# Decoder layer on one core: another order of work in the loop over sequences, and the queries' rotation products made by VectorE

## What was changed

Every engine's list of pieces for a step is put in a new order. The steps begin at -2. Step j now holds all of the latent attention of sequence j but its first two parts of queries and its first scores, which stand in step j - 1 (as the latents do), and all but the first pieces of the cross-attention of sequence j - 2. Only the projection is left for step j + 1. The latents of sequence j + 1 are used up by TensorE before the second values of sequence j, as before.

ScalarE copies only columns 64 to 127 of each head of the queries. VectorE makes both products of columns 0 to 63, straight from `qb`, behind ScalarE's copy; GpSimd keeps the addition. Two waits are new: ScalarE's copies of the latents wait for the last scores of the sequence before, and `xat_max` waits for the transposes of the part that used its buffer before.

In the diff, TensorE's and VectorE's orders are shown in part.

```diff
         def pipeline(eng, step):
 
-            for j in range(-1, LOOP_FROM):
+            for j in range(-2, LOOP_FROM):
                 step(j)
             with eng.Fori(LOOP_FROM, B - 2) as j:
...
-            load_xT(0)
             pipeline(sp, step)
...
             def mla_query_T(i, n):
-                have(pe, g_rp, i, 2 * NCA, 2 * n + 2)
+                have(pe, g_rp, i, NCA, n + 1)
                 for j in range(HC):
                     last = pe.transpose(qb[:, j * 128:(j + 1) * 128], Qs[:, j, :], ident[:])
                 last.then_inc(p_qT, 1)
...
+                if there(j - 1): mla_project(j - 1)
...
-                if there(j - 1): mla_values(j - 1, 1)
...
+                if there(j + 1): mla_latents(j + 1)
+                if there(j - 2): xat_scores(j - 2, 5)
+                if there(j - 2): xat_probs_T(j - 2, 2)
+                if there(j - 1): xat_x_T(j - 1)
+                if there(j): mla_query_T(j, 3)
+                if there(j): mla_probs_T(j, 1)
+                if phase_b_begins(j): route(0)
+                if there(j - 2): xat_values(j - 2, 1)
+                if there(j - 1): xat_qkv(j - 1)
+                if there(j - 2): xat_scores(j - 2, 6)
+                if there(j - 2): xat_probs_T(j - 2, 3)
+                if there(j): mla_scores(j, 3)
+                if there(j): mla_values(j, 1)
+                if there(j + 1): mla_latents_T(j + 1)
...
+                if there(j): mla_values(j, 2)
+                if there(j): mla_probs_T(j, 3)
+                if there(j + 1): mla_query_T(j + 1, 0)
...
             def mla_latents_take(i):
                 have(act, p_aT, i, 1, 1)
+                freed(act, p_s, i, NCA, NCA)
                 act.activation(qAh[:], qb[:, 0:128], ACT.Copy).then_inc(a_aT, 1)
                 act.activation(qBs[:], qb[:, 128:256], ACT.Copy).then_inc(a_aT, 1)
                 act.activation(KT[:], qb[:, 256:384], ACT.Copy).then_inc(a_aT, 1)
 
             def mla_query_take(i, n):
                 have(act, p_q, i, NCA, n + 1)
-                act.activation(Qs[:].rearrange("p h c -> p (h c)"), qb[:], ACT.Copy).then_inc(a_q, 1)
+                act.activation(Qs[:, :, DR:128], qb[:].rearrange("p (h c) -> p h c", h=HC)[:, :, DR:128], ACT.Copy).then_inc(a_q, 1)
 
...
-            def mla_rotate_sine(i, n):
+            def mla_rotate_parts(i, n):
                 have(dve, a_q, i, NCA, n + 1)
                 if n > 0:
-                    have(dve, g_rp, i, 2 * NCA, 2 * n)
+                    have(dve, g_rp, i, NCA, n)
                 else:
-                    freed(dve, g_rp, i, 2 * NCA, 2 * NCA)
+                    freed(dve, g_rp, i, NCA, NCA)
+                pe_part = qb[:].rearrange("p (h c) -> p h c", h=HC)[:, :, 0:DR]
                 dve.tensor_tensor(rsin[:].rearrange("p h (a c) -> p h a c", a=2),
-                                  Qs[:, :, 0:DR].rearrange("p h (a c) -> p h a c", a=2)[:, :, ::-1, :],
+                                  pe_part.rearrange("p h (a c) -> p h a c", a=2)[:, :, ::-1, :],
                                   sine[:].rearrange("p (a c) -> p a c", a=2).unsqueeze(1).to_broadcast([128, HC, 2, DR // 2]),
                                   ALU.mult).then_inc(v_rp, 1)
+                dve.tensor_tensor(rcos[:], pe_part, cosine[:].unsqueeze(1).to_broadcast([128, HC, DR]), ALU.mult)\
+                   .then_inc(v_rp, 1)
 
             def mla_query_T_take(i, n):
...
+                if n >= NPX:
+                    have(dve, q_pT, i, NCX, n - NPX + 1)
+                else:
+                    freed(dve, q_pT, i, NCX, n - NPX + 1 + NCX)
...
+                if there(j - 2): xat_max(j - 2, 5)
+                if there(j - 1): xat_split_x(j - 1)
+                if there(j): mla_max(j, 2)
+                if there(j): mla_query_T_take(j, 3)
+                if there(j - 2): xat_max(j - 2, 6)
+                for e in early_expert(j, 1): expert(0, e)
+                if there(j): mla_out_norm(j, 1)
+                if there(j + 1): mla_latents_lo(j + 1)
+                if there(j): mla_max(j, 3)
+                if there(j - 1): xat_keys(j - 1, 0)
+                if there(j - 1): xat_keys(j - 1, 1)
+                if there(j + 1): mla_rotate_parts(j + 1, 0)
+                if there(j - 2): xat_max(j - 2, 7)
+                if there(j): mla_out_norm(j, 2)
...
             def mla_rotate(i, n):
-                have(gp, a_q, i, NCA, n + 1)
-                gp.tensor_tensor(rcos[:], Qs[:, :, 0:DR], cosine[:].unsqueeze(1).to_broadcast([128, HC, DR]), ALU.mult)\
-                  .then_inc(g_rp, 1)
-                have(gp, g_rp, i, 2 * NCA, 2 * n + 1)
-                have(gp, v_rp, i, NCA, n + 1)
+                have(gp, v_rp, i, 2 * NCA, 2 * n + 2)
+                if n > 0:
+                    have(gp, p_qT, i, NCA, n)
+                else:
+                    freed(gp, p_qT, i, NCA, NCA)
...
...
```

More of the change, by code:

```diff
@@ L686, in step @@
             def step(j):
-                if there(j - 3): xat_probs_T(j - 3, 4)
-                if there(j): mla_latents_T(j)
-                if there(j - 1): mla_values(j - 1, 1)
-                if there(j - 2): xat_keys_T(j - 2)
                 for e in early_expert(j, 0): expert(0, e)
[L694 to L713, removed]
+                if there(j - 1): mla_project(j - 1)
+                if there(j - 2): xat_scores(j - 2, 3)
                 if there(j - 3): xat_probs_T(j - 3, 7)
+                if there(j): mla_query(j, 2)
@@ L715, in step @@
                 if there(j - 3): xat_values(j - 3, 6)
-                if there(j - 1): mla_out_T(j - 1, 3)
+                if there(j - 3): xat_values(j - 3, 7)
+                if there(j): mla_scores(j, 1)
                 if there(j): mla_probs_T(j, 0)
[L718 to L721, removed]
+                if there(j - 3): xat_unfold(j - 3)
@@ L722, in step @@
+                if there(j - 2): xat_scores(j - 2, 4)
                 if there(j - 2): xat_probs_T(j - 2, 0)
[L723 to L726, removed]
+                if there(j): mla_query_T(j, 2)
                 if there(j): mla_values(j, 0)
-                if there(j): mla_scores(j, 1)
-                if phase_b_begins(j): route(0)
@@ L730, in step @@
                 if there(j - 3): xat_out_T(j - 3)
                 if there(j - 2): xat_probs_T(j - 2, 1)
-                if there(j - 2): xat_scores(j - 2, 4)
+                if there(j): mla_query(j, 3)
                 if there(j): mla_out_T(j, 0)
-                if there(j): mla_query_T(j, 2)
-                if there(j - 2): xat_values(j - 2, 0)
-                if there(j + 1): mla_latents(j + 1)
-                if there(j - 3): xat_project(j - 3)
-                for e in early_expert(j, 1): expert(0, e)
@@ L739, in step @@
[L739 to L743, removed]
-                for e in early_expert(j, 2): expert(0, e)
[L745 to L748, removed]
+                if there(j): mla_scores(j, 2)
@@ new lines, in step @@
+                if there(j - 3): xat_project(j - 3)
+                if phase_b_begins(j): prepare_T(0)
+                if there(j + 1): mla_latents(j + 1)
[5 more added lines that the diff above has]
+                if phase_b_begins(j): route(0)
+                if there(j - 2): xat_values(j - 2, 0)
@@ new lines, in step @@
+                if there(j - 2): xat_values(j - 2, 1)
[4 more added lines that the diff above has]
+                if there(j): mla_values(j, 1)
+                for e in early_expert(j, 1): expert(0, e)
+                if there(j + 1): mla_latents_T(j + 1)
+                if there(j - 2): xat_values(j - 2, 2)
+                if there(j - 2): xat_values(j - 2, 3)
@@ new lines, in step @@
+                if there(j - 2): xat_scores(j - 2, 7)
+                if there(j): mla_out_T(j, 1)
+                if there(j - 2): xat_probs_T(j - 2, 4)
+                if there(j - 1): xat_keys_T(j - 1)
+                if there(j + 1): mla_query(j + 1, 0)
+                if there(j): mla_probs_T(j, 2)
+                if there(j - 2): xat_probs_T(j - 2, 5)
+                if there(j - 1): xat_queries_T(j - 1, 0)
+                if there(j): mla_values(j, 2)
+                if there(j): mla_probs_T(j, 3)
@@ new lines, in step @@
+                if there(j + 1): mla_query_T(j + 1, 0)
+                for e in early_expert(j, 2): expert(0, e)
+                if there(j - 2): xat_values(j - 2, 4)
+                if there(j - 1): xat_queries_T(j - 1, 1)
+                if there(j): mla_out_T(j, 2)
+                if there(j - 1): xat_scores(j - 1, 0)
+                if there(j + 1): mla_query(j + 1, 1)
+                if there(j - 2): xat_probs_T(j - 2, 6)
+                if there(j): mla_values(j, 3)
+                if there(j - 1): xat_scores(j - 1, 1)
@@ L749, in step @@
+                if there(j + 1): mla_scores(j + 1, 0)
+                if there(j): mla_out_T(j, 3)
+                if there(j + 1): mla_query_T(j + 1, 1)
```

(150 more changed lines are left out.)

## The computation

```python
def mla(x):                              # 16 heads, per sequence
    q = rmsnorm(x @ wq_a, q_a_ln_w) @ wq_b       # [.., 16, 128 + 64]
    q_nope, q_pe = split(q, 128)
    compressed_kv, k_pe = split(x @ wkv_a, 64)
    k_nope, v = split(rmsnorm(compressed_kv, kv_a_ln_w) @ wkv_b, 128)
    q_pe, k_pe = rope(q_pe), rope(k_pe)          # x * cos + rot * sin
    p = softmax(causal((concat(q_nope, q_pe) . concat(k_nope, k_pe)) * 192 ** -0.5))
    return (p @ v) @ wo
x = layernorm(x + mla(x))
x = layernorm(x + cross_attention(x, ctx_2048, masks))   # 32 heads of 8, 8 groups of keys
x = layernorm(x + experts(x))            # relu(x @ w_fc) ** 2 @ w_proj, top 2 of 8
```

## The kernel as it stood

| | before |
|---|---|
| median of 3 runs | 905.04 us |
| profiled execution: its own time, its span | 904.64 us, 902.8 us |
| busy share TensorE (matmul), VectorE, ScalarE, GpSimd | 89%, 73%, 51%, 55% |
| starts of the residual's load in the 10 looped steps | 199.0 to 528.3 us |
| granted TensorE clock over the span | 0.96 |

### Profiler output for the unedited kernel

One profiled execution on the slowest core, in us unless ns is written; L12 is line 12 of the kernel. 1 busy time (PEld: TensorE's weight loads), 2 busy tenths in 40 slices (PEclk: granted clock), 3 DMA queues, 4 the chain that ended last, 5 costly groups with the idle time before them and its releaser, 6 DMA issues.

```text
span 902.8 us, 18463 instructions
## 1 busy us (share of the span) xinstructions
PE 799.1 (89%) x5968; PEld 675.8 (75%) x5968; DVE 655.5 (73%) x1441; ACT 456.7 (51%) x946; POOL 500.5 (55%) x648
## 2 busy tenths in 40 slices
PE   3677899999999999999999999999888769999995
PEld 3456787787878877878788787887666558989885
DVE  1325688888888898898987988987566545584854
ACT  0414356556565565565655656556544424344432
POOL 0025658758667577585775776756455524344432
PEclk9859999999999999999999999999897869999999
DMA  8230000000000000000000000001000001010000
GB/s 317 95 152 7 13 19 8 7 25 18 7 18 17 12 18 6 24 12 12 18 12 18 18 6 15 18 8 38 1 30 1 7 7 47 1 33 13 1 25 24
DMA packets 25069, 25.48 MB, mean 28 GB/s; under 512 B 4928, under 2 KB 24128, under 8 KB 24384
## 3 DMA queue, kind: packets, MB, share of 16 engines
q1 hardware_dynamic: 25024, 24.91, 8.3%
HBM read 20.71 MB, written 4.19 MB: 28 GB/s over the span
## 4 chain that ended last, share of the span: by engine, by line
PE 49%; DVE 27%; issue 12%; POOL 6%; ACT 3%; DMA 1%; DVEq 1%; POOLq 0%; SPq 0%; ACTq 0%
PE ob L513 10%; PE qb L513 8%; PE sa L513 8%; DVE Px L1182 3%; PE ob L577 3%; PE sa L556 3%; DVE Pa L1109 2%; PE sx L647 2%; PE xo L657 2%; PE ob L584 2%; PE qb L545 2%; DVE QT L1104 2%; PE sx L637 2%; PE sa L563 2%; DVE mxx L1185 2%
## 5 line engine op out<-in xcount | busy, mean ns | idle before, releaser
L1436 POOL TENSOR_TENSOR Px<-Px,mxx 128x512 f32<-128x512 f32 x128 | 134.1, 1053 | 35.3 <-DVE mxx L1185 35.3
L1517 POOL TENSOR_TENSOR hsq<-hr 128x512 f32<-128x512 f32 x64 | 70.8, 1106 | 116.8 <-ACT hr L1021 116.7
L1421 POOL TENSOR_TENSOR rcos<-Qs,cosine 128x256 f32<-128x256 f32 x64 | 52.2, 815 | 106.0 <-ACT Qs L875 105.9
L929 ACT ACTIVATE PTx<-sx 128x512 f32<-128x512 f32 x128 | 75.8, 592 | 64.2 <-PE sx L647 55.0
L1182 DVE TENSOR_TENSOR Px<-sx,comb 128x512 f32<-128x512 f32 x128 | 87.2, 681 | 20.2 <-PE sx L637 20.2
L1430 POOL TENSOR_TENSOR Pa<-Pa,mxa 128x512 f32<-128x512 f32 x64 | 68.5, 1070 | 53.4 <-DVE mxa L1116 53.2
L921 ACT ACTIVATE Px<-Px 128x512 f32<-128x512 f32 x128 | 80.2, 627 | 35.3 <-POOL Px L1436 34.9
L1185 DVE TENSOR_REDUCE mxx<-Px 128x4 f32<-128x512 f32 x128 | 87.9, 686 | 4.4
L1021 ACT ACTIVATE hr<-sa 128x512 f32<-128x512 f32 x64 | 38.2, 597 | 102.8 <-PE sa L513 98.5
L556 PE MATMUL sa<-KT,QT 128*128 128x128 f32 x512 | 73.3, 287 | 16.2 <-DVE QT L1104 16.2
L1359 DVE TENSOR_TENSOR h2l<-hsq,h2h 128x512 fp32r<-128x512 f32 x64 | 50.0, 800 | 51.0 <-POOL hsq L1517 50.7
(11 more groups left out here) (203 smaller groups left out, 2279.3 us busy)
## 6 DMA issues: line engine op xcount, KB each, us to landing
stage<-in_wqnT SPq DMA_DIRECT2D x1, 2048.0 KB, 11.0
stage<-in_wo SPq DMA_DIRECT2D x1, 2048.0 KB, 13.3
xT<-in_xT SPq DMA_DIRECT2D x16, 128.0 KB, 2.8
stage<-in_wfc SPq DMA_DIRECT2D x1, 2048.0 KB, 7.8
stage<-in_wpj SPq DMA_DIRECT2D x1, 2048.0 KB, 13.4
x_res<-in_x SPq DMA_DIRECT2D x16, 128.0 KB, 2.0
ctxT<-in_ctxT SPq DMA_DIRECT2D x16, 128.0 KB, 2.5
x_hbm<-x SPq DMA_DIRECT2D x16, 128.0 KB, 1.7
```

What stands on the lines that cost most here:

```text
L929: act.activation(PTx[:, n % 2, :], sx[1][:], ACT.Copy).then_inc(b_pT, 1)
L1436: gp.tensor_tensor(scores, scores, mxx[:, n, :].unsqueeze(2).to_broadcast([128, HC, 128]), ALU.subtract)\
L1517: gp.tensor_tensor(hsq[:, m, :], hr[:, m, :], hr[:, m, :], ALU.mult).then_inc(f_q, 1)
```

## Timing with the edit

Faster: a run takes 3.7% less time than it did.

The kernel after takes 871.1 us (median of 4 runs, 868.76 to 875.67) beside 905.26 us of the kernel before on the same chip: ratio 0.9632, interval 0.9587 to 0.9677.

A forecast was written before the change was run, and what follows sets the result against it. The prediction took TensorE to bound the loop, with only its idle time to be won. About 14 steps at 0.8 to 1 us, ends counted zero, gave 905 - 12 = 893 us, range 879 to 909.

The forecast's parts named there:

- The new order wins half to two thirds of TensorE's waits: In the looped steps, the new order removes 0.8 to 1 us of TensorE's idle time a step, 11 to 14 us overall.
- Only the idle time of 1.6 us a step can be won: In a looped step of 36.6 us, a new order can win only TensorE's 1.6 us of idle time.
- the matmuls' term: On TensorE in the loop, the matmuls take 35 us of a 36.6 us step, and the change leaves them as they are.
- The rotation costs little by itself: Rotation of the queries: VectorE about 0.25 us more a step, GpSimd 4 x 0.779 us less, ScalarE's half copy about 0.385 us.
- VectorE, at 88%, has room: In the loop, VectorE, busy 123.00 us in 140, can still take the rotation's about 0.25 us more a step.
- The ends: First scores a step earlier, last latent attention sooner: some us more, or taken back if the experts' early parts collide; counted zero.
- The strongest way to the other side: Second values wait behind the next latents' norm, 1.10 us more in each of 14 steps: about 920 us; slower had 0.21.

## Afterwards

### Why the prediction was wrong: it took a half to two thirds of the idle time shown, and the change gave more than all of it

The forecast was 893 us, by 12 us of TensorE's waits in the loop; the kernel took 871.1 us. The main cause of the outcome is the loop, which gave 30 of the 35 us between the two profiled executions (539.2 to 509.0 us for 15 steps), and there it is the new order together with the new rotation: the order alone took 893.8 us, the rotation alone 899.9 us, and both 871.1 us. The two alone are worth 10 and 4 us, together 34. In the 15 steps of the loop the order alone won 5.5 us, the rotation alone 2.6 us, and both 30.2 us.

- **The new order wins half to two thirds of TensorE's waits: the waits went, but the order alone didn't do it.** With both parts of the change the idle time shown for it fell from 1.5 to 0.2 us of a step, more than was forecast. With the new order alone it was still 1.45 us, at other places: 1.04 and 0.41 us ahead of two transposes of the queries. In the kernel after no wait was left for the transposed queries (1.10 us before) or the normalised outputs (0.43 us).
- **Only the idle time of 1.6 us a step can be won, as the matmuls take the other 35 us: wrong.** All of that idle time would be 22 us over 14 steps, and the loop gave 30. The step fell by 2.2 us, from 36.6 to 34.4 us. Busy time holds gaps and short waits that the modelled ends cover. A part of the cross-attention values costs 0.36 us alone and 0.57 us for two back to back, and the new order has three such pairs in a step. With another piece put between the two of each pair the kernel took 882.4 us, of which a part is a new wait of 0.21 us a step behind them. Mis-sized was the matmuls' term: busy time a step went from 35.0 us (133.84 of 140 x 36.6) to 34.1 us (138.76 of 140 x 34.4).
- **The rotation costs little by itself: wrong in the new order, where it is worth 23 us** (893.8 to 871.1 us). The sum compared durations only: 0.85 us in place of 0.785 us on VectorE, and less for a GpSimd that has time. It left out two things. First, GpSimd's product (0.72 us) isn't hidden behind VectorE's, where GpSimd comes late from the subtraction of a maximum; TensorE then waited 1.04 and 0.41 us a step for the addition, with the order alone. Second, VectorE's product out of SBUF isn't a longer piece of work but a held one, which stands still beside GpSimd's instructions: the forecast read the mean of 785 ns, but among the 64 of the kernel before the shortest took 415 ns and the longest 1195 ns. With only the sine product moved to PSUM, in the new order, the kernel took 884.8 us: 9 us come from that, and the other 13.7 us from moving the cosine product off GpSimd to VectorE and halving ScalarE's copy, which no run parted from each other. Moving the product off GpSimd is worth nothing while VectorE reads SBUF: with both products there the kernel took 893.9 us, as with the order alone.
- **VectorE, at 88%, has room: wrong for the new step.** With both products on VectorE but out of SBUF, 1.5 us more of VectorE's time a step went with a step 1.5 us longer. In the kernel after VectorE is busy 93% and waits for another engine for 9.3 us in 280. It and TensorE bound the loop together: a longer list on either, the parted pairs or the held products, made the step longer. The last 7% are hardly a reserve: of 20.6 us in 280 in which it isn't busy, 9.3 us are those waits, and for the other 11.3 us the profile shows no wait.
- **The ends were counted as zero.** The tail, from the last addition of the residual on, is 270.5 and 270.4 us, so there it was right. The start gave 5.0 us: the first addition starts at 93.1 us before and at 88.1 us after, at 90.5 us with the order alone and at 89.3 us with the rotation alone.
- **The strongest way to the other side, a new wait of TensorE behind the next latents, didn't come.** No wait is shown before the second values or the transposes of the latents; the one wait of TensorE in the step shown is 0.20 us.

Our reading is that the errors have one root: the forecast took each wait as a thing by itself. When one copy of the transposed queries was moved forward in VectorE's old list and nothing else, its wait fell from 1.10 to 0.20 us, waits of 0.48, 0.24 and 0.16 us (0.59 less 0.43) came up elsewhere, and the kernel took 910.9 us, beside 903.9 us before. A fixed list serves several chains at once. The new rotation took 0.72 us a part off GpSimd's list and the held products off VectorE's, and only with that did the new order leave TensorE almost no wait.

What stays open is how the 0.9 us a step by which busy TensorE time fell divides. With the order alone it fell from 35.0 to 34.6 us, about what three pairs save (3 x 0.15 us). With the rotation added, under the same list of TensorE, it fell to 34.1 us. As the list is the same, we take these 0.5 us for waits too short to show; one is seen, the two transposes ahead of those of the queries, with 0.50 us from start to start in place of 0.28 us and no wait in the profile. How much of the 13.7 us is ScalarE's shorter copy wasn't tried.

### What to carry to other kernels

Where several engines work through fixed lists and feed each other, as here, an order and the length of a piece may not be priced apart (10 and 4 us alone, 34 together): test a new order together with the change that takes work off the engine which comes late, and expect one moved piece to move the wait. Ahead of a forecast, read from start to start what a piece costs alone and beside its like, since busy time hides it, and read the shortest and the longest time of an instruction beside its mean: 0.42 and 1.2 us for the same shape meant here that GpSimd held VectorE up, and reading one operand from PSUM ended it.

### What the runs showed of the hardware

VectorE's products of two operands in SBUF took between 411 and 1203 ns with the new order alone, and with one operand in PSUM between 412 and 425 ns, in all 64 instances of the kernel after. Forms of the tile, in ns min/median/max, from the order alone:

```profile
L1088 DVE TENSOR_TENSOR rsin<-Qs,sine x64: 411/426/1203, 50.4 to 601.0; 128x256 f32<-128x256 f32 x64
L1417 POOL TENSOR_TENSOR rcos<-Qs,cosine x64: 721/732/974, 50.4 to 602.3; 128x256 f32<-128x256 f32 x64
```

and from the kernel after:

```profile
L1089 DVE TENSOR_TENSOR rsin<-qb,sine x64: 412/417/425, 50.2 to 574.9; 128x256 f32<-128x256 f32 x64
```

With the order alone 31 of the 64 took more than 0.45 us. All 31 began while a GpSimd instruction ran, and none of the other 33 did. With both products on VectorE out of SBUF, a long one began at 418.95 us and ended at 420.21 us, 0.27 us behind a GpSimd instruction that ran from 418.79 to 419.94 us. In the kernel after, a product out of PSUM begins beside the same kind of GpSimd instruction and isn't held:

```profile
421.48 1.14 POOL L1435 TENSOR_TENSOR Px<-Px,mxx 128x512 f32<-128x512 f32 x1 [2.32 <-DVE mxx L1187]
421.64 0.42 DVE L1089 TENSOR_TENSOR rsin<-qb,sine 128x256 f32<-128x256 f32 x1
```

The Trainium skill, page "SBUF — State Buffer", section "SBUF: two separate sides", says that VectorE and GpSimd share one pair of ports as an exclusive lock: whichever starts first keeps it for its whole instruction, GpSimd's on the one side, VectorE's in a two-port mode or with two SBUF inputs (this only against a GpSimd instruction that reads SBUF) on the other. By that rule reading one input from PSUM takes VectorE's product out of the contest; the trace agrees, with 425 ns as the longest of 64.

Beside the products the contention stayed, and at one place it grew. VectorE's normalisation of a sequence, one tensor in SBUF and scalars, took 533 ns on average in the old order and takes 1192 ns in the new one. Groups of the kernel after, 300 to 580 us:

```profile
L1144 DVE TENSOR_SCALAR x<-r,mv,rs 128x256 f32<-128x256 f32 x8 | 9.5, 1192 | 0.0
```

One of them began at 401.32 us, while a GpSimd instruction ran to 401.42 us, and ended at 402.57 us, 0.15 us behind GpSimd's next one (401.38 to 402.42 us).

A part of the cross-attention values, on tiles of 32 columns among pieces on the whole array, costs 0.36 us alone and 0.57 / 2 = 0.285 us in a pair. The Trainium skill, page "TensorEngine Tiling (Array Packing)", section "Key Properties", says that changing the tiling mode drains TensorE. That agrees with a saving of 0.15 us for each pair, though no run here parts a drain from the load of the next weights.
